# The body of an exact-maximum branch rolled into two loops, and nine expert weights issued in one place

**Profiler page.** How to read it: one execution, slowest core, us unless ns; L and a number is a source line. 1 busy time by engine, 2 the same in 40 slices (tenths; PEclk the granted TensorE clock), 3 DMA queues, 4 the chain that set the end, 5 groups by cost and what they waited for, 6 DMA issues and landing times. The chain is left out here.

```text
span 478.9 us, 9892 instructions
## 1 busy us (share of the span) xinstructions
PE 398.1 (83%) x3946; PEld 274.3 (57%) x3946; DVE 218.2 (46%) x665; ACT 259.5 (54%) x313; POOL 47.6 (10%) x53
## 2 busy tenths in 40 slices
PE   5776958089899949809999999999999999996693
PEld 2665846066455425405666766666676666665592
DVE  2879476324675401311422427523235642246876
ACT  3452553047486745804777675877766677730120
POOL 5525326000211100000000000000000000000000
PEclk9798898559999998957999999999999999998998
DMA  8110660346756486470414345233232300000000
GB/s 264 43 51 27 111 140 27 54 70 81 122 133 157 110 177 162 93 121 2 62 32 65 51 81 70 38 51 59 43 57 49 54 1 1 1 0 1 12 0 12
DMA packets 22641, 32.17 MB, mean 67 GB/s; under 512 B 2688, under 2 KB 15936, under 8 KB 22592
## 3 DMA queue, kind: packets, MB, share of 16 engines
q1 hardware_dynamic: 22592, 31.49, 34.4%
HBM read 23.58 MB, written 5.44 MB: 61 GB/s over the span
## 5 line engine op out<-in xcount | busy, mean ns | idle before, releaser
L851 ACT ACTIVATE probs<-ps 128x1024 f32<-128x1024 f32 (+1 forms) x208 | 200.3, 1023 | 121.4 <-PE ps L616 120.7
L616 PE MATMUL ps<-qst,kst 96*128 96x256 bf16 (+1 forms) x832 | 115.2, 279 | 24.4 <-DMA qst<-shp 11.6
L616 PEld LDWEIGHTS ps<-qst,kst 96*128 96x128 bf16 (+1 forms) x832 | 76.0, 100 | 65.8 <-issue 31.1
L629 PE MATMUL ps<-probs,vst 128*9 128x256 f32 (+1 forms) x1664 | 104.3, 387 | 0.5 <-DVE osb L1039 0.5
L657 PE MATMUL ps<-xsT,late 128*128 128x256 f32 x288 | 75.8, 393 | 21.0 <-issue 11.5
L657 PEld LDWEIGHTS ps<-xsT,late 128*128 128x128 f32 x288 | 50.8, 194 | 30.7 <-issue 14.6
L629 PEld LDWEIGHTS ps<-probs,vst 128*9 128x9 f32 (+1 forms) x1664 | 39.8, 91 | 48.7 <-issue 16.3
L1199 DVE SCALAR_TENSOR_TENSOR mid<-mid,ps 128x512 f32<-128x512 f32 x36 | 24.7, 685 | 78.2 <-ACT mid L816 78.2
L668 PE MATMUL ps<-late,mid 128*128 128x128 f32 x288 | 39.9, 279 | 1.2 <-DVE mid L1199 0.7
L668 PEld LDWEIGHTS ps<-late,mid 128*128 128x128 f32 x288 | 37.0, 194 | 4.3 <-issue 1.9
L816 ACT ACTIVATE mid<-ps 128x512 f32<-128x512 f32 x36 | 21.6, 600 | 31.6 <-PE ps L657 31.6
(11 more groups left out here) (150 smaller groups left out, 304.2 us busy)
## 6 DMA issues: line engine op xcount, KB each, us to landing
kst<-key_parts SPq DMA_DIRECT2D x144, 100.1 KB
key_parts<-late SPq DMA_DIRECT2D x12, 300.0 KB, 4.9
late<-in_w_moe SPq DMA_DIRECT2D x9, 384.0 KB, 9.3
late<-in_ctxT SPq DMA_DIRECT2D x4, 800.5 KB, 11.4
qst<-qparts SPq DMA_DIRECT2D x36, 64.0 KB
key_parts<-late SPq DMA_DIRECT2D x4, 300.8 KB, 9.5
xsT<-in_xT SPq DMA_DIRECT2D x1, 512.0 KB, 3.8
xs<-in_x SPq DMA_DIRECT2D x1, 512.0 KB, 8.8
```

Source lines behind the costliest of these rows:

```text
L616: last = pe.matmul(ps[0:LK[k], 2 * (m % 2) + j // 2, (j % 2) * S:(j % 2 + 1) * S], kst[0:ROWS, s, j, 128 * k:128 * k + LK[k]], qst[0:ROWS, ...
L629: last = pe.matmul(ps[32 * j:32 * j + VW, O_BANK, 0:S], vst[0:LK[k], b, k, HG * g + j, :], probs[0:LK[k], m % NP, j * S:(j + 1) * S], star ...
L851: sc.activation(probs[0:LK[k], m % NP, :], ps[0:LK[k], 2 * (m % 2):2 * (m % 2) + 2, :].rearrange("p b n -> p (b n)"), ACT.Exp, scale=SCALE ...
```

**Timings so far.**

- median of 3 runs: 479.05 us (478.12 to 480.92)
- the profiled execution: 480.72 us, span 478.9 us
- TensorE (PE) busy: 398.1 us, 83%
- ScalarE (ACT) busy: 259.5 us, 54%
- VectorE (DVE) busy: 218.2 us, 46%
- scores, L616, 832 matmuls: 115.2 us
- values, L629, 1664 matmuls: 104.3 us
- experts' first products, L657, 288 matmuls: 75.8 us
- expert weights, L395, 9 transfers of 384 KB: 9.3 us from issue to landing (median)
- key groups, L326, 144 transfers: 100.1 KB each

**Computes.**

```python
# x: (4, 256, 128); ctx: (4, 1601, 128); 16 heads of 8
x = layernorm(x + chunked_self_attention(x))
q, k, v = x @ Wq + bq, ctx @ Wk + bk, ctx @ Wv + bv          # split into 16 heads
attn = softmax(q k^T / sqrt(8))                              # per batch and head, 256 x 1601
x = layernorm(x + (attn v) @ Wo + bo)
w = softmax over the two largest of x @ gate_w, 0 elsewhere  # (4, 256, 8)
out = sum_e w_e * (silu(x @ ew1_e) * (x @ ew2_e)) @ ew3_e    # 8 experts
out = out + (silu(x @ sw1) * (x @ sw2)) @ sw3                # the shared one
x = layernorm(x + out)
```

**Change tried.** TensorE's body of the exact maxima had one loop over the heads, with two query tiles, four blocks of keys and nine products written out in it, and all that twice. It becomes a loop over heads and query tiles around a loop over the four blocks, with nine products written out. The semaphore for scored blocks now counts blocks, and the wait for the loaded keys moves from TensorE to VectorE. SyncE issues the nine expert weights together ahead of key group 6, where it issued three each ahead of groups 6, 7 and 8.

```diff
@@ SyncE
             for q in range(6, U):
-                if q < 9:
-                    for e in EXPERTS[3 * (q - 6):3 * (q - 6) + 3]:
+                if q == 6:
+                    for e in EXPERTS:
                         sp.dma_start(moe_w[:, e, :], w_moe[e]).then_inc(ld["moe"], 16)
                 if q == 7:
                     stack_queries(2)
@@ TensorE, exact_maxima2(c)
                     pe.wait_ge(s1_exp, U)
                     if c:
                         pe.wait_ge(exp_done, STEPS)
-                    for i in range(2):
-                        pe.wait_ge(max2_loaded[c], 16 * (i + 1))
-                        with pe.Fori(0, H) as h:
-                            for a in range(CHUNKS):
-                                pe.wait_ge(max2_q_ready[c], 2 * h + 2 * H * i + a + 1)
-                                pe.wait_ge(max2_taken[c], 2 * h + 2 * H * i + a + 1)
-                                for k in range(4):
-                                    for m in range(PARTS * PARTS):
-                                        last = pe.matmul(ps[:, k, 0:401], max_q[:, m // PARTS, :], max_k[:, m % PARTS, 400 * k:400 * k + 401], start=(m == 0), stop=(m == PARTS * PARTS - 1))
-                                last.then_inc(max2_scored[c], 1)
+                    with pe.Fori(0, 4 * H) as h:
+                        with pe.Fori(0, 4) as k:
+                            pe.wait_ge(max2_q_ready[c], h + 1)
+                            pe.wait_ge(max2_taken[c], h + 1)
+                            for m in range(PARTS * PARTS):
+                                last = pe.matmul(ps[:, bass.ds(k, 1), 0:401], max_q[:, m // PARTS, :], max_k[:, m % PARTS, bass.ds(400 * k, 401)], start=(m == 0), stop=(m == PARTS * PARTS - 1))
+                            last.then_inc(max2_scored[c], 1)
                     pe.wait_ge(max2_taken[c], 4 * H + 1)
@@ VectorE, shift2(c)
                     for i in range(2):
+                        ve.wait_ge(max2_loaded[c], 16 * (i + 1))
                         with ve.Fori(0, H) as h:
                             for a in range(CHUNKS):
...
-                                ve.wait_ge(max2_scored[c], 2 * h + (2 * H * i + a + 1))
+                                ve.wait_ge(max2_scored[c], 8 * h + 4 * (2 * H * i + a + 1))
```

**Predicted.** From 160 to 240 us everything was taken to wait for TensorE, which stands still twice. Savings of 11.5 + 3 + 3.5 + 1 = 19 us, 17 kept, gave 462 us, between 456 and 467.

**After the run.** The edit saved 4.6% of the run time.

The changed kernel takes 457.72 us (median of 4 runs, 456.62 to 460.64) beside 479.99 us for the kernel before (4 runs, 478.12 to 482.09): a ratio of 0.9544, 95% interval 0.9482 to 0.9607, or 22.3 us less. The ratios of this text are taken over single fast launches and differ a little from the quotient of two medians. The profiled execution took 457.29 us, its span 455.0.

A forecast was written before the change was run, and what follows sets the result against it.

The forecast's parts named there:

- the jump: Before step 52, TensorE skipping the never-run body of exact maxima: 3.5 of 6.55 us off, perhaps 1 more of slow clock.
- The slow clock: TensorE's reduced clock after its two stops: about 3 us saved behind the longer, perhaps 1 behind the shorter.
- The sum: Whole kernel: 11.5 + 3 + 3.5 + 1 = 19 us saved, of which 17 kept.
- the stop ahead of the first expert: After the gate's products, TensorE waits for late expert weights: all 11.51 us go, plus about 3 of slow clock.
- The landing of nine weights: Issued at 170.15, 3.46 MB at 166 GB/s need 21 us, landing near 191, before the gate is through at 204.19.
- the remainder: Before step 52, a short body still leaves some 3 us of the 6.55 us stop, as a jump remains.
- The other jump: Before the first cross scores: hidden behind the shifts' transfer, so it gives nothing.
- The slow rival: Before step 52, TensorE's code queues behind all nine weights: stop grows by 20.7 us, kernel about 485; chance of slower 0.03.
- The gain that was held back: Whole kernel: ScalarE's exponentials take up some of the gain, so 17 us kept of 19.

**Why the prediction came out, and which steps of it missed.**

**The main cause.** The kernel became faster, 457.72 us against 479.99, because TensorE no longer stands still twice: for 11.51 us ahead of the first expert, where it waited for the last expert weights, and for 6.55 us at the jump over a body of code that never runs. In the changed kernel's trace nothing is left of the first stop, and at the second place TensorE waits 0.77 us for ScalarE; that makes 17.3 us. The slow clock behind each stop (0.52 of full speed in the long one, the lower level of 1.2 GHz) makes most of the rest: the first four expert products took 2.04 us before and 1.11 after. Counted from the first cross score, the row of products behind the first expert begins 22.3 us sooner (104.7 us against 127.0), and the end comes 20.4 us sooner.

**The sum: one large term right, one too small.** The forecast gave the stop ahead of the first expert 14.5 us with its slow clock, the jump 4.5, and kept 17 us in all, where 22.3 were measured; the time came out near the fast end of its range. From the gate's products to the second row of value products behind them it is 20.4 us in the kernel before (203.58 to 223.96) and 6.1 in the changed one (192.02 to 198.12): 14.3 us, as forecast. From the last scores ahead of the jump to the next row of scores behind a row of value products it is 12.4 us (172.26 to 184.69) and 5.0 (168.10 to 173.13): 7.4 us, where 4.5 were forecast.

**The stop ahead of the first expert: right that it goes, and half right on why the weights were late.** The forecast said that the last three weights stood behind a key load that waits for scores. For the time of their issue that holds, but the wait was short: 2.0 us, to 197.13, and then 3.0 us in which SyncE issued the nine transfers of that key group. What it left out is the larger part: behind these 0.9 MB the weights took up to 14.5 us to land. With them issued after the same wait, but ahead of the nine transfers, they landed within 5.7 us of issue, and the stop was gone (463.74 us, one run). When TensorE arrived sooner as well, through the short body, even that was too late: SyncE was busy until 193.81 with issuing nine query copies and three shifts, and a stop of 8.90 us came back (467.48 us, one run). So the weights were late because they stood last in one engine's fixed order of issue: behind 0.9 MB of keys, and behind query copies that took 12.7 to 18.4 us to issue, which in the kernel before the wait for scores still outlasted. In the kernel before the last of them had landed by 215.6 at the latest (issued at 201.1), and TensorE went on at 215.70; code was not what it waited for here, as no packet began on the profile's queue of instructions from 194.0 to 216.9.

**The landing of nine weights: the rate was too low.** The forecast took 166 GB/s, the mean of a stretch mixed with key loads in small pieces, and so 21 us for the nine. They had all landed 18.0 us after the first was issued, and the transfers moved 238 GB/s in the middle of that stretch. The sign didn't hang on it: 21 us after 165.99 would still have been 5 us before the gate's products.

**The jump: the mechanism fits, the remainder was mis-sized.** About 3 us were to be left, as a jump remains; no row gave these 3 us. With nine products in the body nothing of the stop is left, in three kernels. With the long body and next to no transfers running, the stop was 2.62 us (one run); with transfers running it was 5.11, 6.55 and 7.64 us in three kernels. So some 2.6 us are the price of jumping over the long body at all, and the other 2.5 to 5 come from the crowd. The packets on the queue of instructions, placed to 0.1 us, show where these go (the kernels with the long body; us but for the share):

| kernel | DMA share in the stop | stop begins to code packet begins | code packet to next product | stop |
|---|---|---|---|---|
| SyncE held until the jump is done | 0.03 | 0.1 | 2.5 | 2.62 |
| last three weights ahead of the keys | 0.75 | 2.0 | 3.1 | 5.11 |
| the kernel before | 0.99 | 3.6 | 3.0 | 6.55 |
| all nine weights together | 1.01 | 5.0 | 2.7 | 7.64 |

From the packet on it is always 2.5 to 3.1 us; what grows with the crowd is the time until the packet begins. That TensorE waits for this code is read from these times; no run changes the arrival of code by itself.

The Trainium skill, "Runtime: NRT & Kernel Launch", section "Instruction fetch mechanics", says that code is fetched in blocks of 16 KiB and that a taken branch whose target isn't in the blocks at hand has to wait for a fetch. The trace agrees as far as it shows: 34 packets on the queue of instructions carried 0.56 MB before, some 16.5 KB each, and 31 carried 0.51 MB after.

**The other jump: put at nothing, and worth about 1 us.** TensorE jumps over the same body once more, ahead of the first cross scores, in a stop that by the profile ends with the shifts' transfer. The forecast held the jump to be hidden there. That stop was 11.03 to 11.74 us in the four kernels with the long body and 10.44 to 10.61 in the four with a shorter one, 11.61 and 10.61 in the two compared here. How the body reaches a stop that a transfer ends isn't shown.

**The two halves are not a sum.** The forecast added them. By the stretch from the first cross score to the first expert, the weights alone gave 11.1 us (118.7 to 107.6), the short body alone 0.9 (to 117.8), both together 19.6 (to 99.1). The short body alone takes TensorE through the gate 8.55 us sooner, and there it meets the same late weights: its stop is 19.11 us in place of 11.51. The short body alone took 477.79 us, ratio 0.9877 (0.9784 to 0.9969), and the weights alone took 467.6, ratio 0.9701 (0.9598 to 0.9804). The timed ratios are too wide to show this by themselves; the traces do.

**The slow rival did not come.** Code queueing behind all nine weights would have made the jump's stop 27 us. With the long body and all nine weights in flight it was 7.64 us, 1.1 more than before, and the code began to arrive between 175.0 and 175.1, when weights were still landing (the last not before 182). The Trainium skill, "DMA: Bandwidth & Descriptors", section "Queues, rings and completion order", says that a transfer engine takes turns between the queues that have work for it, one packet each; the trace agrees in that code came through in the middle of the weights.

**The gain that was held back.** 2 us were taken off the sum, as ScalarE's exponentials were to take up some of the gain. The trace gives back 1.9 us between the first experts and the end. But the granted clock of the last 79 us was 0.90 after and 0.95 before, so ScalarE need not be the reason; no run tells, and that the size fits may be luck.

**What to carry to other kernels.**

When one stop on the busiest engine goes, look at what the next stop waits for: if that is a transfer in another engine's fixed order, the time won is only spent waiting there, and the two have to be mended together. Put transfers that are needed at a known time, and whose room is free, ahead of the ones that wait or are slow to issue. A long body written out in a branch that is rarely taken isn't free: here the jump over it cost 2.62 us with next to no transfers running, and 5.11 to 7.64 us in the crowd.

**What the runs showed of the hardware.**

Issuing a transfer isn't always quick: in the kernel before, one of the nine query copies took SyncE 0.61 us at the least and 3.50 at the most, and 4.05 at the most in the kernel with the short body and the last three weights ahead of key group 7 (rows of these copies: duration in ns, least, median, most, first and last start):

```profile
L343 SPq DMA_DIRECT2D qst<-qparts x9: 613/1777/4052, 173.2 to 191.0; - x9
```

The crowd of transfers seems to have reached TensorE through its code without any jump, too: with 36 products in the body and all nine weights issued together TensorE stood for 1.64 us between two value products of one row, at a DMA share of 1.01, and went on 2.5 us after a packet of code began to arrive. So that the changed kernel shows no such stop may also hang on where its code blocks happen to end; this wasn't tried.
